# Two graph layers on one core: TensorE's small matmul groups put next to each other

## The chip, the core and the metric

The kernel runs on one NeuronCore of a Trainium2 chip. TensorE multiplies matrices into PSUM (eight banks here), VectorE, ScalarE and GpSimd work element by element, and SyncE issues all DMAs. Each engine runs its own instructions in the order of its program; semaphores make one engine wait for another. The metric is the time of one execution on the device in microseconds (us), the median over runs.

## What is computed

128 graphs of 64 nodes with 384 features each go through two attention layers, each with a residual and a layer norm. `x` is 128x64x384 in float32, `adj` says which nodes are linked.

```python
# layer 0: masked attention with 6 heads of 64
q, k, v = heads(x @ Wq + bq), heads(x @ Wk + bk), heads(x @ Wv + bv)
probs = softmax(q @ k.T / 8 + where(adj, 0, -9e15))
x1 = layernorm(x + (probs @ v) @ Wf + bf)
# layer 1: additive attention with 12 heads of 32
h = x1 @ W                                   # per head
logit = tanh(h) @ w_src + (tanh(h) @ w_dst).T
a = softmax(where(adj, leaky_relu(logit, 0.2), -999))
f = elu(a @ h + b)
gate = sigmoid(x1 @ H_w.T + H_b)
out = layernorm(x1 + gate * f + (1 - gate) * x1)
```

## The kernel before

The 8192 nodes are cut into 32 chunks of 256 (four graphs). The chunks run through a pipeline of five stages, written by hand: in step T chunk T is in stage 0 (queries, keys, values, scores, first softmax), chunk T-1 in stage 1 (probabilities times values, output projection, first layer norm to x1), T-2 in stage 2 (x1 transposed, h, tanh, terms, gate), T-3 in stage 3 (logits, second softmax, a), T-4 in stage 4 (a times h, elu, gate, z, second layer norm). x_low and x_high of chunk T+1 run in step T too. Steps T = 0 to 5 are unrolled, T = 6 to 29 are a loop of twelve rounds of two steps, T = 30 to 36 are unrolled again. Each engine has a function `step` in which its pieces of all stages stand in the order in which it runs them, under `if on(k)` (is there a chunk T-k). Nothing else sets the order.

A float32 product is made of three products of rounded halves (`product`, L715 to L717), so each chunk needs the high and the low half of x, x1 and the first layer's context: ScalarE writes the high halves (xh, x1h, ch), GpSimd or VectorE the low ones (xl on GpSimd L401, x1l on GpSimd L418, cl on VectorE L650).

TensorE's step, before: query and key products (L715, xh with wq and wk; the logits L765 come behind the first third), transposes of x1 (L731) into banks 2 and 3, value product, transposes of the first layer's probabilities s (L787) into banks 2 and 3, scores (L796), probabilities times values (L810, "values" below), the w1 product of x1 (h), transposes of z into banks 6 and 7, transposes of h, the wf product, terms (L841), three gate products (hw) with a group of transposes of a behind each of the first two (banks 4 and 5, then 6 and 7), and a times h (L868). "Small groups" are the transposes, scores, values, terms and a times h; "products" are the wide ones.

Names used in what follows, with their lines:

- VectorE: elu L604, minus_x1 L607, gated L612, plus_x1 L616 (writes z), no_edge L621, leaky L625 (two halves, each the maximum of a logit and 0.2 of it), mask1 L627, max1 L630, edge_bias L589 (the mask as a number, from a byte tile), sum1 L635 and L653, scores out L641, max0 L645, ctx_low L650, recip1 L656, first_probs1 L658 (first half of a times the reciprocal of its sum; both inputs in SBUF), statistics of z L662 and L665, residual L596, x1 L689.
- GpSimd: sub1 L414 and L421, x1_low L418, x_low L401, sub0 L426, second_probs1 L429 (the second half of a), inverse standard deviation of z L407 and L409 (a power) and its shift L434 and L436, all four 128x2, probs0 L439, xb L447.
- ScalarE: el L493 and L496, q and k L502 and L503, 0.2 of the logits L481, x1h L515, x1T L518, v L523, p0T L528, x_high L469, ch L537, exp1 L473, h L544, exp0 L547, tanh L552, result L557, terms L562, gate L567, p1T L573.

z lies in banks 6 and 7 from its transposes until ScalarE's result has read it, so the second a group waits for both halves of the result (`s_res`):

```python
if g == 0:
    wait_apart(pe, *last(T, on, (s_p1a, 3, 1, 1)), *last(T, on, (s_p1b, 3, 1, 1)),
               *last(T, on, (s_s0_sb, 0, 2, 2), (s_lrelu, 3, 2, 1)))
else:
    wait_apart(pe, *last(T, on, (s_res, 4, 2, 2), (s_cl, 1, 2, 2)))
flipped(4 + 2 * g, lambda j: a1[:, j, g * P:(g + 1) * P], J1).then_inc(s_t1, 1)
```

`last(T, on, uses)` takes the first of its uses whose chunk exists.

Of the kernel before, what the change touches and what calls it, by code (L numbers as in the profile page):

```python
# [6 lines left out]
def graph_attention_pair(nc, x_tok, x_feat, adj_heads, adj_nodes, wq, bq, wk, bk, wv, bv, wf, bf,  # L7
# [48 lines left out]
    with ctx:  # L56
# [313 lines left out]
        def _(pool):  # L370
# [26 lines left out]
            def input_low(T, par, on, k):  # L397
                i = (par + k) % 2
                wait(pool, s_xh, T, on, k, 1, 1)
                wait(pool, s_v, T, on, k + 2, 2, 2)  # L400
                pool.tensor_tensor(xl[i][:, :, :], xt[i][:, :, :], xh[i][:, :, :].bitcast(F32),  # L401
                                   ALU.subtract).then_inc(s_xl, 1)

            def inverse_std(T, on, k, s_moments, s_eps, s_done, n, eps):

                wait(pool, s_moments, T, on, k, 2, 2)
                pool.tensor_tensor(ve[n][:, :], mv[n][:, :, 1], eps, ALU.add).then_inc(s_eps, 1)  # L407
                wait(pool, s_eps, T, on, k, 1, 1)
                pool.tensor_tensor(rstd[n][:, :], ve[n][:, :], power[:, :], ALU.pow).then_inc(s_done, 1)  # L409

            def step(T, par, on):
                if on(3):
                    wait(pool, s_max1, T, on, 3, 2, 1)
                    pool.tensor_tensor(a1_part(0), a1_part(0), stat1(0, 0), ALU.subtract).then_inc(s_sub1, 1)  # L414
                if on(2):
                    wait(pool, s_x1t_sb, T, on, 2, 2, 2)
                    wait(pool, s_gate, T, on, 3, 3, 3)
                    pool.tensor_tensor(x1l[:, :, :], x1T[par][:, :, :], x1h[:, :, :].bitcast(F32), ALU.subtract).then_inc(s_x1l, 1)  # L418
                if on(3):
                    wait(pool, s_max1, T, on, 3, 2, 2)  # L420
                    pool.tensor_tensor(a1_part(1), a1_part(1), stat1(0, 1), ALU.subtract).then_inc(s_sub1, 1)  # L421
                if on(-1):
                    input_low(T, par, on, -1)
# [3 lines left out]
                if on(3):  # L427
                    wait(pool, s_rec1, T, on, 3, 2, 2)
                    pool.tensor_tensor(a1_part(1), a1_part(1), stat1(2, 1), ALU.mult).then_inc(s_p1b, 1)  # L429
                if on(4):  # L430
                    inverse_std(T, on, 4, s_mv2, s_ve2, s_rstd2, 1, eps_last[:, :])
                    wait(pool, s_rstd2, T, on, 4, 1, 1)
                    wait(pool, s_res, T, on, 5, 2, 2)
                    pool.tensor_tensor(ve[1][:, :], mv[1][:, :, 0], rstd[1][:, :], ALU.mult).then_inc(s_mean2, 1)  # L434
                    wait(pool, s_mean2, T, on, 4, 1, 1)
                    pool.tensor_tensor(shift[:, :], zero[:, :], ve[1][:, :], ALU.subtract).then_inc(s_shift2, 1)  # L436
# [3 lines left out]
                if on(1):  # L440
                    inverse_std(T, on, 1, s_mv, s_ve, s_rstd, 0, eps_first[:, :])
# [8 lines left out]
            input_low(-1, 1, lambda k: k == -1, -1)  # L450
# [3 lines left out]
        def _(act):  # L454
# [10 lines left out]
            def input_high(T, par, on, k):  # L465
                i = (par + k) % 2
                wait_dma(act, s_x_in, T, par, on, k)
                wait(act, s_v, T, on, k + 2, 2, 2)
                act.activation(xh[i][:, :, :], xt[i][:, :, :], ACT.Copy).then_inc(s_xh, 1)  # L469

            def exp1(T, on, part):
                wait(act, s_sub1, T, on, 3, 2, part + 1)
                act.activation(a1_part(part), a1_part(part), ACT.Exp).then_inc(s_exp1, 1)  # L473

            def leaky(T, on):

                if on(3):
                    for part in range(2):
                        wait(act, s_logit, T, on, 3, 2, part + 1)
                        wait(act, s_t1, T, on, 4, 2, 2)  # L480
                        act.activation(a1_half(part), logits(part), ACT.Copy, scale=ALPHA).then_inc(s_slope, 1)  # L481

            input_high(-1, 1, lambda k: k == -1, -1)
# [4 lines left out]
            def step(T, par, on):  # L488
                if on(4):
                    for g in range(G):  # L490
                        wait(act, s_pv1, T, on, 4, 1, 1)
                        wait(act, s_u1, T, on, 5, 2, 2)
                        act.activation(tokens_of(el, g), six(bank[2 + g]), ACT.Relu,  # L493
                                       bias=b1_neg[:, :], scale=-1.0).then_inc(s_neg, 1)
                    wait(act, s_neg, T, on, 4, 2, 2)
                    act.activation(el[:, :, :], el[:, :, :], ACT.Exp, scale=-1.0).then_inc(s_el, 1)  # L496
                if on(0):
                    for m in range(KT):
                        wait(act, s_qk, T, on, 0, 3, m + 1)
                        wait(act, s_s0, T, on, 1, 1, 1)  # L500
# [3 lines left out]
                        if m == 0:  # L504
                            leaky(T, on)
# [23 lines left out]
                if on(3):  # L529
                    exp1(T, on, 0)  # L530
# [373 lines left out]
```

## Time and profile before

| | |
|---|---|
| median of three runs | 1004.43 us (1002.65 to 1004.71) |
| the profiled execution | 1002.98 us, its span 1001.2 us |
| TensorE matmuls, busy | 907.4 us (91%) |
| TensorE weight loads, beside them | 817.9 us (82%) |
| VectorE | 757.6 us (76%) |
| ScalarE | 626.1 us (63%) |
| GpSimd | 504.9 us (50%) |
| TensorE's granted clock, mean | 0.967 of 2.4 GHz |

The page shows shares of busy time, TensorE's granted clock in slices, the chain of work that ended last, and the costliest groups. The timelines show each engine's instructions in order of time, with the idle time before an instruction and who ended it. A matmul's length there includes its way through the array; what one costs is the distance from its start to the next one's. The slices show the clock at nine tenths or more of its full level in all but the last four.

### The profile page before, as it was taken

How to read it: one execution, taken by the hardware profiler on the slowest of the kernel's cores; microseconds unless marked ns; L12 is line 12 of the kernel's file. 1: busy time of each engine (PE TensorE's matmuls, PEld its weight loads, DVE VectorE, ACT ScalarE, POOL GpSimd, SP SyncE). 2: the span in 40 equal slices, each digit the busy share in tenths (PEclk: the TensorE clock that was granted, in tenths of full speed). 3: DMA queues.
4: the chain of work that ended last, by engine and by line, in shares of the span. 5: the costliest groups of instructions: out<-in, count | busy, mean ns of one | idle time of the engine just before them, and what ended most of it. 6: DMA issues, size and time to landing. Idle time of an engine off the chain costs nothing. (4 is left out here: it accounts for less than half of the span.)

```text
span 1001.2 us, 33245 instructions
## 1 busy us (share of the span) xinstructions
PE 907.4 (91%) x13094; PEld 817.9 (82%) x13094; DVE 757.6 (76%) x1229; ACT 626.1 (63%) x1256; POOL 504.9 (50%) x467
## 2 busy tenths in 40 slices
PE   4799999999999999999999999999999999996541
PEld 4788988988889888888888898888988888885431
DVE  2446887887888778778887787788878778887653
ACT  4345676666666666666666666666766666665442
POOL 3445554456655454565555446655444466543221
PEclk9999999999999999999999999999999999997775
DMA  7201111111011111111111111111111111000000
GB/s 202 81 22 38 39 57 55 56 55 46 27 35 54 54 54 54 54 34 38 36 54 54 54 54 54 32 39 36 54 54 54 54 54 33 24 6 23 23 21 32
DMA packets 51613, 47.39 MB, mean 47 GB/s; under 512 B 18800, under 2 KB 51440, under 8 KB 51568
## 3 DMA queue, kind: packets, MB, share of 16 engines
q1 hardware_dynamic: 51568, 46.76, 15.6%
q8 instruction: 32, 0.52, 0.2%
q14 instruction: 13, 0.11, 0.0%
HBM read 32.58 MB, written 14.16 MB: 47 GB/s over the span
## 5 line engine op out<-in xcount | busy, mean ns | idle before, releaser
L414 POOL TENSOR_TENSOR a<-a,st 128x768 f32<-128x768 f32 x32 | 47.2, 1476 | 314.7 <-DVE st L630 314.7
L715 PE MATMUL pair<-xh,wq_hi 128*128 128x256 f32 x288 | 87.4, 303 | 20.4 <-POOL xl L401 14.4
L502 ACT ACTIVATE qT<-pair,bq_col 128x256 f32<-128x256 f32 x96 | 45.6, 475 | 93.0 <-PE pair L717 93.0
L689 DVE TENSOR_SCALAR x<-y,mv,rstd 128x384 f32<-128x384 f32 x64 | 74.1, 1197 | 34.6 <-POOL rstd L409 34.6
L557 ACT ACTIVATE res<-pair,shift,rstd 128x384 f32<-128x384 f32 x64 | 39.5, 668 | 91.8 <-POOL shift L436 91.8
L715 PE MATMUL pair<-x1h,hw_hi 128*128 128x256 f32 x288 | 90.0, 313 | 0.0
L604 DVE SCALAR_TENSOR_TENSOR u<-el,b_neg,pair 128x384 f32<-128x384 f32 x64 | 36.4, 611 | 61.9 <-ACT el L496 61.9
L715 PE MATMUL pair<-xh,wk_hi 128*128 128x256 f32 x288 | 80.9, 281 | 0.0
L716 PE MATMUL pair<-xl,wq_hi 128*128 128x256 f32 x288 | 80.8, 281 | 0.0
L717 PE MATMUL pair<-xh,wq_lo 128*128 128x256 f32 x288 | 80.8, 280 | 0.0
L716 PE MATMUL pair<-xl,wk_hi 128*128 128x256 f32 x288 | 80.6, 280 | 0.0
L715 PEld LDWEIGHTS pair<-xh,wq_hi 128*128 128x128 f32 x288 | 54.4, 189 | 32.1 <-issue 28.7
L717 PE MATMUL pair<-xh,wk_lo 128*128 128x256 f32 x288 | 80.6, 280 | 0.0
L716 PE MATMUL pair<-x1l,hw_hi 128*128 128x256 f32 x288 | 80.2, 278 | 0.0
L717 PE MATMUL pair<-x1h,hw_lo 128*128 128x256 f32 x288 | 79.9, 278 | 0.0
L429 POOL TENSOR_TENSOR a<-a,st 128x768 f32<-128x768 f32 x32 | 67.8, 2119 | 23.2 <-DVE st L656 23.2
L715 PE MATMUL pair<-w_hi,x1h 128*128 128x384 f32 x192 | 69.9, 364 | 9.4 <-POOL x1l L418 9.4
L627 DVE COPY_PREDICATED_SCALAR a<-no_edge,masked_val 128x768 f32 x64 | 69.7, 1089 | 7.5 <-issue 2.6
L401 POOL TENSOR_TENSOR xl<-xt,xh 128x768 fp32r<-128x768 f32 x32 | 60.2, 1882 | 29.6 <-ACT xh L469 28.7
L715 PE MATMUL pair<-wf_hi,ch 128*128 128x384 f32 x192 | 69.0, 360 | 2.0 <-issue 2.0
L715 PEld LDWEIGHTS pair<-x1h,hw_hi 128*128 128x128 f32 x288 | 54.0, 187 | 17.4 <-DVE y L596 11.5
L715 PE MATMUL pair<-wv_hi,xh 128*128 128x384 f32 x192 | 68.0, 354 | 0.0
(129 smaller groups left out, 3111.1 us busy)
## 6 DMA issues: line engine op xcount, KB each, us to landing
xt<-x_feat SPq DMA_DIRECT2D x32, 384.0 KB, 3.4
xtok<-x_tok SPq DMA_DIRECT2D x32, 384.0 KB, 4.0
out<-res SPq DMA_DIRECT2D x32, 384.0 KB, 2.5
terms_scratch<-terms SPq DMA_DIRECT2D x96, 16.0 KB
adj<-adj_heads SPq DMA_DIRECT2D x32, 32.0 KB, 3.1
adj<-adj_nodes SPq DMA_DIRECT2D x64, 16.0 KB, 3.1
sum_left<-terms_scratch SPq DMA_DIRECT2D x64, 12.0 KB
sum_right<-terms_scratch SPq DMA_DIRECT2D x32, 24.0 KB
```

What stands on the lines that cost most here:

```text
L401: pool.tensor_tensor(xl[i][:, :, :], xt[i][:, :, :], xh[i][:, :, :].bitcast(F32), ALU.subtract).then_inc(s_xl, 1)
L414: pool.tensor_tensor(a1_part(0), a1_part(0), stat1(0, 0), ALU.subtract).then_inc(s_sub1, 1)
L429: pool.tensor_tensor(a1_part(1), a1_part(1), stat1(2, 1), ALU.mult).then_inc(s_p1b, 1)
L502: act.activation(qT[:, m, :], b[:, 0:C], ACT.Identity, bias=bq_col[:, m:m + 1]).then_inc(s_qk_sb, 1)
L557: act.activation(res[par][:, g, :].rearrange("p (f h n) -> p h f n", h=2, n=N), rows_of(g), ACT.Identity, bias=shift[:, g:g + 1], scale=rs ...
L604: dve.scalar_tensor_tensor(tokens_of(u, g), tokens_of(el, g), b1_neg1[:, :], six(bank[2 + g]), ALU.add, ALU.max).then_inc(s_u1, 1)
L627: dve.copy_predicated(a1[:, j, :], no_edge[:, :].unsqueeze(1).broadcast_to([P, J1 // 2, C]), masked_val[:, :].unsqueeze(2).broadcast_to([P ...
L689: dve.tensor_scalar(x1[:, g, :], y[:, g, :], mv[0][:, g, 0:1], rstd[0][:, g:g + 1], ALU.subtract, ALU.mult).then_inc(s_x1, 1)
L715: pe.matmul(out_ap, lh, rh, start=(k == 0), stop=False)
L716: pe.matmul(out_ap, lh, rl, start=False, stop=False)
L717: mm = pe.matmul(out_ap, ll, rh, start=False, stop=(k == KT - 1))
```

## The change

TensorE: the transposes of the first layer's probabilities stand right behind those of x1, ahead of the value product, and write banks 6 and 7 instead of 2 and 3; scores and values so follow the value product together. Both groups of transposes of a stand behind the terms, ahead of all three gate products. The waits move with the groups: the probabilities' transposes now wait for the second leaky half (`s_lrelu`) of the same step, which values waited for.

The other engines' pieces are cut into named functions, and their orders follow. On VectorE, no_edge comes first; leaky(0) and gated, mask1(0), leaky(1), max1(0), plus_x1 alternate; edge_bias moves from behind max1 to behind ctx_low; first_probs1 moves from behind recip1 to between the two residuals; sum0 and recip0 move to the step's end. On ScalarE, x_high moves up to behind the 0.2 of the logits, p0T's halves move around x1T and v, p1T's four copies stand ahead of the three gates. On GpSimd, only the inverse standard deviation of y moves ahead of probs0. No instruction on data is added or taken away, and all have the sizes they had.

TensorE, from the terms to the end of a step in the unrolled part behind the loop, before (`thT,w_terms` are the terms, `x1h,hw_hi` and `x1h,hw_lo` the first and last kind of a gate product, `p1T,h` is a times h):

```order
L841 MATMUL pair<-thT,w_terms 32x256 x3
...
L717 MATMUL pair<-x1h,hw_lo 128x256
L731 MATMUL pair<-ident,a 128x64 x12
L715 MATMUL pair<-x1h,hw_hi 128x256
...
L731 MATMUL pair<-ident,a 128x64 x12
...
L868 MATMUL pair<-p1T,h 32x64 x48
```

and now:

```order
L1002 MATMUL pair<-thT,w_terms 32x256 x3
L893 MATMUL pair<-ident,a 128x64 x24
L877 MATMUL pair<-x1h,hw_hi 128x256
...
L879 MATMUL pair<-x1h,hw_lo 128x256
L1027 MATMUL pair<-p1T,h 32x64 x48
```

The two groups of twelve have become one of 24 ahead of the first gate product.

VectorE, from edge_bias to the first residual of a step behind the loop, before (`bias_m` is edge_bias, `cl` is ctx_low, `st` and `a` belong to the second softmax, `s_0` and `st_0` to the first):

```order
L589 TENSOR_SCALAR bias_m<-adj 128x256
L635 TENSOR_REDUCE st<-a 128x12
L641 SCALAR_TENSOR_TENSOR s_0<-pair,bias_m 128x384 x2
L645 TENSOR_REDUCE st_0<-s_0 128x12
L650 TENSOR_TENSOR cl<-pair,ch 128x6x64 x2
L653 TENSOR_REDUCE st<-a 128x12
L656 RECIPROCAL st<-st 128x12 x2
L658 TENSOR_TENSOR a<-a,st 128x768
L662 BN_STATS ln<-pair 128x6 x2
L665 BN_AGGR mv<-ln 128x2 x2
```

and now:

```order
L683 SCALAR_TENSOR_TENSOR s_0<-pair,bias_m 128x384
L706 TENSOR_TENSOR cl<-pair,ch 128x6x64
L690 TENSOR_REDUCE st_0<-s_0 128x12
L706 TENSOR_TENSOR cl<-pair,ch 128x6x64
L675 TENSOR_SCALAR bias_m<-adj 128x256
L764 TENSOR_REDUCE st<-a 128x12
L769 RECIPROCAL st<-st 128x12
L807 BN_STATS ln<-pair 128x6 x2
L812 BN_AGGR mv<-ln 128x2 x2
L713 TENSOR_TENSOR y<-pair,xb 128x384
L774 TENSOR_TENSOR a<-a,st 128x768
```

Edge_bias (L675) now stands right ahead of the second sum of a (L764), and first_probs1 (L774) behind the statistics of z and the first residual.

The diff of TensorE's step, whole but for lines in between:

```diff
                 if on(2):
                     wait_apart(pe, *last(T, on, (s_x1, 2, 2, 2)),
-                               *last(T, on, (s_u1, 4, 2, 2), (s_terms_lo, 3, 1, 1), (s_t0_sb, 2, 2, 2)))
+                               *last(T, on, (s_u1, 4, 2, 2), (s_terms_lo, 3, 1, 1)))
                     flipped(2, lambda i: x1[:, i % G, i // G * P:(i // G + 1) * P], KT * G).then_inc(s_x1t, 1)
+                if on(1):
+                    wait_apart(pe, *last(T, on, (s_p0, 1, 1, 1)), *last(T, on, (s_lrelu, 3, 2, 2), (s_cl, 2, 2, 2)))
+                    for i in range(2 * J0):
+                        for c in range(2):
+                            r, j = slice(c * N, (c + 1) * N), i % J0
+                            mm = pe.transpose(bank[6 + c][:, i * N:(i + 1) * N], s0[prev][r, i // J0, j * P:(j + 1) * P], ident[r, r])
+                    mm.then_inc(s_t0, 1)
...
-                if on(1):
-                    wait_apart(pe, *last(T, on, (s_p0, 1, 1, 1)), *last(T, on, (s_x1t_sb, 2, 2, 2)))
...
-                            mm = pe.transpose(bank[2 + c][:, i * N:(i + 1) * N], s0[prev][r, i // J0, j * P:(j + 1) * P], ident[r, r])
-                    mm.then_inc(s_t0, 1)
...
-                    wait_apart(pe, *last(T, on, (s_v_sb, 1, 2, 2)), *last(T, on, (s_t0_sb, 1, 2, 2)),
-                               *last(T, on, (s_lrelu, 3, 2, 2), (s_cl, 2, 2, 2)))
+                    wait_apart(pe, *last(T, on, (s_v_sb, 1, 2, 2)), *last(T, on, (s_t0_sb, 1, 2, 2)))
...
+                if on(3):
+                    wait_apart(pe, *last(T, on, (s_p1a, 3, 1, 1)), *last(T, on, (s_p1b, 3, 1, 1)),
+                               *last(T, on, (s_s0_sb, 0, 2, 2), (s_lrelu, 3, 2, 1)))
+                    flipped(4, lambda j: a1[:, j, 0:P], J1).then_inc(s_t1, 1)
+                    wait_apart(pe, *last(T, on, (s_res, 4, 2, 2), (s_cl, 1, 2, 2)))
+                    flipped(6, lambda j: a1[:, j, P:2 * P], J1).then_inc(s_t1, 1)
                 for m in range(KT):
...
-                    if on(3) and m < G:
```

GpSimd's new step, whole; VectorE's, from its first to its last moved piece:

```diff
+            def step(T, par, on):
+                sub1(T, par, on, 0)
+                x1_low(T, par, on)
+                sub1(T, par, on, 1)
+                x_low(T, par, on)
+                sub0(T, par, on)
+                second_probs1(T, par, on)
+                z_inverse_std(T, par, on)
+                z_shift(T, par, on)
+                y_inverse_std(T, par, on)
+                probs0(T, par, on)
+                biased_x(T, par, on)
...
+                missing_edges(T, par, on)
+                elu(T, par, on, 0)
+                elu(T, par, on, 1)
+                minus_x1(T, par, on)
+                leaky(T, par, on, 0)
+                gated(T, par, on)
+                mask1(T, par, on, 0)
+                leaky(T, par, on, 1)
+                max1(T, par, on, 0)
+                plus_x1(T, par, on)
+                mask1(T, par, on, 1)
+                max1(T, par, on, 1)
+                sum1(T, par, on, 0)
+                scores_out(T, par, on, 0)
+                recip1(T, par, on, 0)
+                scores_out(T, par, on, 1)
+                ctx_low(T, par, on, 0)
+                max0(T, par, on)
+                ctx_low(T, par, on, 1)
+                edge_bias(T, par, on)
+                sum1(T, par, on, 1)
+                recip1(T, par, on, 1)
+                z_stats(T, par, on, 0)
+                z_stats(T, par, on, 1)
+                z_moments(T, par, on, 0)
+                z_moments(T, par, on, 1)
+                residual(T, par, on, 0)
+                first_probs1(T, par, on)
+                residual(T, par, on, 1)
...
```

## Rows read from the trace of the kernel before

**Rows 1.** Timeline of TensorE: start us, length us, engine, line, out<-in, shapes, [idle before <-releaser]

```profile
504.99 0.38 PE L715 MATMUL pair<-xh,wq_hi 128*128 128x256 f32 x1 [0.37 <-issue]
...
533.38 0.39 PE L715 MATMUL pair<-xh,wq_hi 128*128 128x256 f32 x1
...
541.04 0.59 PE L731 MATMUL pair<-ident,x 64*128 64x64 f32 x12
541.55 0.44 PE L715 MATMUL pair<-wv_hi,xh 128*128 128x384 f32 x1
...
544.93 0.58 PE L787 MATMUL pair<-ident,s 64*128 64x64 f32 x12
...
546.68 0.93 PE L810 MATMUL pair<-p0T,v 64*64 64x64 f32 x48 [0.30 <-ACT p0T L528]
547.53 0.45 PE L715 MATMUL pair<-w_hi,x1h 128*128 128x384 f32 x1
...
551.13 0.59 PE L731 MATMUL pair<-ident,z 64*128 64x64 f32 x12 [0.20 <-DVE cl L650]
551.56 0.59 PE L731 MATMUL pair<-ident,h 64*128 64x64 f32 x12
...
555.42 0.63 PE L841 MATMUL pair<-thT,w_terms 128*32 128x256 f32 x6
...
558.97 0.59 PE L731 MATMUL pair<-ident,a 64*128 64x64 f32 x12
...
560.73 1.16 PE L868 MATMUL pair<-p1T,h 64*32 64x64 f32 x96
```

**Rows 2.** The same view in the third step, gate products and the next query product

```profile
71.12 0.38 PE L715 MATMUL pair<-x1h,hw_hi 128*128 128x256 f32 x1
...
74.29 0.28 PE L715 MATMUL pair<-xh,wq_hi 128*128 128x256 f32 x1
```

**Rows 3.** The same view of VectorE: an early operation, then the step of rows 1

```profile
27.79 1.03 DVE L589 TENSOR_SCALAR bias_m<-adj 128x256 f32<-128x256 uint8 x1
...
535.54 1.14 DVE L604 SCALAR_TENSOR_TENSOR u<-el,b_neg,pair 128x384 f32<-128x384 f32 x2 [1.43 <-ACT el L496]
...
539.94 0.95 DVE L625 TENSOR_TENSOR a<-a,pair 128x768 f32<-128x768 f32 x1
540.98 1.09 DVE L627 COPY_PREDICATED_SCALAR a<-no_edge,masked_val 128x768 f32 x1
...
546.12 0.43 DVE L589 TENSOR_SCALAR bias_m<-adj 128x256 f32<-128x256 uint8 x1
...
549.10 0.95 DVE L645 TENSOR_REDUCE st<-s 128x12 f32<-128x768 f32 x1
549.97 1.01 DVE L650 TENSOR_TENSOR cl<-pair,ch 128x384 fp32r<-128x384 f32 x2
...
552.02 0.95 DVE L658 TENSOR_TENSOR a<-a,st 128x768 f32<-128x768 f32 x1
```

**Rows 4.** The same view of ScalarE, same step

```profile
555.98 1.24 ACT L557 ACTIVATE res<-pair,shift,rstd 128x384 f32<-128x384 f32 x2 [2.73 <-POOL shift L436]
```

**Rows 5.** The same view of GpSimd, same step

```profile
544.57 1.83 POOL L418 TENSOR_TENSOR x1l<-x1T,x1h 128x768 fp32r<-128x768 f32 x1
...
547.97 1.87 POOL L401 TENSOR_TENSOR xl<-xt,xh 128x768 fp32r<-128x768 f32 x1
550.14 1.48 POOL L426 TENSOR_TENSOR s<-s,st 128x768 f32<-128x768 f32 x1 [0.30 <-DVE st L645]
552.19 2.12 POOL L429 TENSOR_TENSOR a<-a,st 128x768 f32<-128x768 f32 x1 [0.57 <-DVE st L656]
...
554.54 0.70 POOL L409 TENSOR_TENSOR rstd<-ve,power 128x2 f32<-128x2 f32 x1
```

**Rows 6.** TensorE's timeline, first product of the second step

```profile
28.72 0.39 PE L715 MATMUL pair<-xh,wq_hi 128*128 128x256 f32 x1 [1.44 <-POOL xl L401]
```

**Rows 7.** Busy time by stretch: from:to, length, PE PEld DVE ACT POOL, PEclk, DMA

```profile
45.00:46.00 1.00, 1.00 (x5) 1.00 (x4) 0.04 (x1) 0.84 (x1) 0.06 (x1) 0.50 0.86 253
```

More of the change, by code:

```diff
@@ L395, in _, with x_low, sub0 @@
             mark_rows(1)
[L397 to L423, printed above, removed]
+            def x_low(T, par, on, k=-1):
+                if on(k):
+                    i = (par + k) % 2
+                    wait(pool, s_xh, T, on, k, 1, 1)
+                    wait(pool, s_v, T, on, k + 2, 2, 2)
+                    pool.tensor_tensor(xl[i][:, :, :], xt[i][:, :, :], xh[i][:, :, :].bitcast(F32),
+                                       ALU.subtract).then_inc(s_xl, 1)
+            def sub0(T, par, on):
                 if on(0):
@@ new lines, in x1_low, with sub1 @@
+            def x1_low(T, par, on):
+                if on(2):
+                    wait(pool, s_x1t_sb, T, on, 2, 2, 2)
+                    wait(pool, s_gate, T, on, 3, 3, 3)
+                    pool.tensor_tensor(x1l[:, :, :], x1T[par][:, :, :], x1h[:, :, :].bitcast(F32), ALU.subtract).then_inc(s_x1l, 1)
+            def sub1(T, par, on, part):
+                if on(3):
+                    wait(pool, s_max1, T, on, 3, 2, part + 1)
+                    pool.tensor_tensor(a1_part(part), a1_part(part), stat1(0, part), ALU.subtract).then_inc(s_sub1, 1)
@@ L451, in _ @@
+            x_low(-1, 1, lambda k: k == -1)
             steps(pool, step)
@@ new lines, in result, with weights_high @@
+            def result(T, par, on, g):
+                if on(4):
+                    wait(act, s_shift2, T, on, 4, 1, 1)
+                    wait_dma(act, s_out, T, par, on, 6)
+                    act.activation(res[par][:, g, :].rearrange("p (f h n) -> p h f n", h=2, n=N), rows_of(g), ACT.Identity,
+                                   bias=shift[:, g:g + 1], scale=rstd[1][:, g:g + 1]).then_inc(s_res, 1)
+            def weights_high(T, par, on):
+                if on(0) and not on(1):
+                    for n in range(3, len(ORDER)):
+                        high_half(n)
@@ L484, in _ @@
+            x_high(-1, 1, lambda k: k == -1)
             high_half(2)
@@ L559, in step @@
[L559 to L573 removed]
+                below_zero(T, par, on, 0)
@@ new lines, in leaky, with mask1 @@
+            def leaky(T, par, on, part):
+                if on(3):
+                    wait(dve, s_slope, T, on, 3, 2, part + 1)
+                    dve.tensor_tensor(a1_half(part), a1_half(part), logits(part), ALU.max).then_inc(s_lrelu, 1)
+            def mask1(T, par, on, part):
+                if on(3):
+                    j = slice(part * J1 // 2, (part + 1) * J1 // 2)
+                    wait_apart(dve, *last(T, on, (s_lrelu, 3, 2, part + 1)), *last(T, on, (s_no_edge, 3, 1, 1)))
+                    dve.copy_predicated(a1[:, j, :], no_edge[:, :].unsqueeze(1).broadcast_to([P, J1 // 2, C]),
+                                        masked_val[:, :].unsqueeze(2).broadcast_to([P, J1 // 2, C])).then_inc(s_msk1, 1)
```

472 lines of the change are left out of this document (260 added, 212 removed).

## Prediction

> **What bounds the kernel now.** I read the busy line of the page first (TensorE is far ahead of the others), then TensorE's timeline of one full step, then those of VectorE, ScalarE and GpSimd in the same step. A step that runs all five stages (28 of them, T = 4 to 31, 24 of these in the loop) goes from one query product to the next: 533.38 - 504.99 = 28.39 us [rows 1]. In it TensorE stands idle twice, 0.30 before the first layer's values (for p0T) and 0.20 before the z transposes (for cl). Only the first is worth anything: the h transposes behind z wait for ScalarE's copy of h anyway, 4.03 after the w1 product began (547.53 to 551.56) [rows 1], so z starting 0.20 sooner moves nothing. Every second step adds 0.37 at the loop's jump (the idle time in the row at 504.99). TensorE is the bound; what counts is its own work and whatever it is made to wait for.
>
> All times below count from a step's first query product (533.38 = 0).
>
> **What TensorE's new order saves.** A group of 12 transposes between wide products takes 0.51 (541.04 to 541.55), one followed by another small group 0.43 (551.13 to 551.56) [rows 1], and the products beside it lose about 0.1 on each side. First half: the score transposes move to just behind those of x1, so the copy of p0T falls under the value product and its 0.30 goes; with the joined x1 group and the end of the scores about 0.1 more. Second half: from the terms to the last product takes 560.73 - 555.42 = 5.31 now. In the new order it is terms 0.47, transposes 0.43 and 0.51, then three gate products in a row, 74.29 - 71.12 = 3.17 where an early step has them so [rows 2], and 0.09 to enter the next small group: 4.67. So 0.42 + 0.64 = 1.06 a step, 30 us in 28 steps, if no new wait comes. But the moved groups carry two waits that had slack where they stood.
>
> **The first wait: score transposes on the leaky maximum.** They now write the banks in which the second half of the logits stood, so they wait for leaky(1) of the same step. VectorE starts elu at 2.16 (behind exp of the last values; nothing moves that) and, right behind its 1.14, minus_x1 at 3.33 [rows 3]. Then come, in the new order, leaky(0), gated, mask1(0), leaky(1): 0.95 each and 1.09 for the mask, each starting 0.08 before its forerunner ends (549.10 + 0.95 against 549.97 [rows 3]). Leaky(1) starts at 7.0 and ends at 7.96; with about 0.15 for the signal the transposes start at 8.11. TensorE is there at 7.66 + 0.41 = 8.07. Cost 0.05 (0 to 0.3). The value product then starts at 8.63 and takes 3.38 (541.55 to 544.93); scores and values take 0.85 each (546.68 to 547.53) [rows 1]; the w1 product starts at 13.72 instead of 14.15.
>
> **The second wait: the a transposes on the result.** The second a group writes banks 6 and 7, where z lies until ScalarE has written both halves of the result. The result ends now at 555.98 + 1.24 = 557.22, or 23.84 [rows 4], and that group starts at 25.6: 1.7 of slack. In the new order TensorE is there at 13.72 + 4.03 + 3.86 (551.56 to 555.42) + 0.47 + 0.43 = 22.51. So the result must come 1.3 earlier, or TensorE waits. Its path: ctx_low, max0, ctx_low, edge_bias, sum1(1), recip1(1) on VectorE; second_probs1, the inverse standard deviation and the shift on GpSimd; the result on ScalarE.
>
> The first layer's values start at 12.87, and the first half of ch is there about 1.5 later: ctx_low(0) 14.4, max0 14.86 (half of the 0.93 to the next but one [rows 3]) to 15.8, ctx_low(1) 15.73, edge_bias 16.2. On GpSimd meanwhile, sub1(0) ends at about 11.05, if plus_x1 (8.76 to 9.72, two SBUF inputs) holds it as first_probs1 holds second_probs1 (below). Then x1_low 1.83, sub1(1) 1.48, x_low 1.87 [rows 5], each 0.05 before the last one's end: sub0 starts at 16.03, its maximum ready since 15.9. Thus **edge_bias arrives 0.15 to 0.2 behind sub0**. Rows show what that costs. Now, edge_bias starts at 546.12 under x1_low, which runs to 546.40, and ends at 546.55, 0.15 after it [rows 3, 5]; early on it started at 27.79 under x_low, took 1.03 and ended at 28.82 [rows 3], when the product that waits for x_low had just started, at 28.72 [rows 6]. It cannot run beside a GpSimd operation that began first. In the new place it ends at 17.5 + 0.15 = 17.66 instead of 16.4. Behind it on VectorE are sum1(1) (to 18.53) and recip1(1) (to 18.78), and GpSimd's second_probs1 waits for them: start 18.86.
>
> The reverse case is second_probs1 itself: 2.12, each time with first_probs1 beside it (552.02 + 0.95), where sub0 of the same shape takes 1.48 [rows 3, 5]. GpSimd loses 0.64 while VectorE works on two SBUF tensors. The change moves first_probs1 behind residual(0), so second_probs1 should take 1.48 and end at 20.33. But first_probs1 then starts at about 20.6 (w1 13.72, h 17.75, wf 18.27, its first half there 1.9 later, residual 0.44), in the middle of the small GpSimd operations (1.67 from the end of second_probs1 to the result: 555.98 - 552.19 - 2.12). No row shows a 128x2 GpSimd operation beside such a VectorE one. Bounds: 0, and the 0.64 of second_probs1, or 0.85 if first_probs1 first waits out the 0.70 of the power [rows 5] and then holds the operations behind it. I take 0.65 to 0.85, from the row nearest in kind, second_probs1: same instruction, same engine. The result then starts at 22.65 to 22.85 and ends 1.24 later; with 0.12 for the signal the second a group starts at 24.0 to 24.2, 1.5 to 1.7 late.
>
> The Trainium skill, SBUF — State Buffer, "Who interferes with whom", states this as a rule: a VectorE instruction with two SBUF inputs, or one in a mode that uses both ports, contends with a GpSimd instruction that reads SBUF, and the one that issues first keeps the port for its whole length. The trace agrees for wide operations (2.12 against 1.48). By that rule the small ones are held too, which is the 1.5 to 1.7; without it the wait would be 0.85.
>
> **The sum.** Second a group at 24.1, + 0.51 + 3.26 = 27.87 for the last product, against 560.73 - 533.38 = 27.35 now [rows 1]: +0.52 a step (0.42 to 0.62), +14.6 in 28. The jump's 0.37, twelve times, may shrink, since the sequencer is no longer held right before the last group: 0 to -4.4, I take -2.2. Early steps: x_high moves ahead of the later query copies, so x_low is ready before the second step's product, which now waits 1.44 for it [rows 6]; with the p0T wait and the gates in a row in T = 2 and 3, less what follows late anyway, I take -2 (-4 to 0). The last four steps: first_probs1 sits before GpSimd's small operations there too, +1 (0 to +3). Together +11.4. The profiled execution took 1002.98 and the median of the three runs is 1004.43, so 1014.4 to 1015.9; forecast **1015**.
>
> **Rivals.** *The result comes in time* (the other side, 0.15): x_low ends after 16.2 instead of 16.08, so edge_bias gets in at its end, as now under x1_low. Sum1(1) then starts at 16.6, the result at 20.9 to 21.7, and the second a group waits 0 to 0.5: 0.5 to 1.0 saved a step, 14 to 28, with the other terms 17 to 31: 972 to 987. It decides at 0.15 to 0.2 us between the arrivals of two engines. *Small operations aren't held* (0.18): wait 0.85, last product at 23.36 + 0.51 + 3.26 = 27.13, -0.22 a step, -6 and -3 from the rest: 990 to 1000. *A tie* (0.07) between this and the forecast, the hold being partial: 1002 to 1006. *The clock falls* (0.10): terms, a group, 1.6 idle and a group make 3 us of small work and idle time. After the second step's scores and values and a wait for cl, the granted clock was 0.50 from 45 to 46, the lower level, 1.2 GHz, with TensorE fully busy [rows 7]. The three gate products would take about 3 more at that level; one step in four gives +20: 1020 to 1040. Against it: that is the only such stretch ahead of the last steps, and in the steps between them waits of 0.2 to 0.4 leave the clock alone. *The forecast*: 0.50, 1007 to 1021.
>
> **How the numbers follow.** Faster 0.15 + 0.18 = 0.33; same (within 0.2%, 2 us, about what a measurement of this kernel can tell) 0.07; slower 0.50 + 0.10 = 0.60. The range 988 to 1026 leaves out the first rival and most of the clock's, and takes in the rest, some 0.8.
>
> **What would show it.** In the changed kernel's profile: no idle time before the first layer's values; edge_bias over 1 us long with sub0 beside it; second_probs1 at 1.48; a small GpSimd operation, or first_probs1, stretched by the other; 1.5 idle before the second a group, released by the result; a step of 28.9. It is wrong if edge_bias takes 0.2 to 0.5 and the a groups start without idle time: then steps of 27.4 to 27.9.

## The result and the profile after

The changed kernel takes **1009.47 us** (median of 7 runs, 1007.29 to 1012.01) against 1003.24 for the kernel before, run beside it (7 runs, 1001.49 to 1004.93). The ratio is 1.0059, 95% interval 1.0042 to 1.0076: slower by 0.6%. The forecast was slower, at 1015, with 988 to 1026 as its range. The profiled execution took 1009.75, its span is 1008.0; that of the kernel before is 1001.2, so 6.8 us have to be found. One run in this document, the profiled one of the last experiment (1033.03 us), is counted as slow and stands outside its kernel's median and ratio.

Page of the changed kernel, head, and the busy line:

```profile
span 1008.0 us, 33466 instructions
...
PE 893.5 (89%) x13094; PEld 815.0 (81%) x13094; DVE 728.1 (72%) x1229; ACT 622.1 (62%) x1256; POOL 525.5 (52%) x467
```

Groups by line and shape of the same kernel (line, engine, operation, out<-in, shapes, count | busy us, mean ns of one | idle us before them and what ended it): edge_bias, the power of the second normalisation, and TensorE's a transposes.

```profile
L675 DVE TENSOR_SCALAR bias_m<-adj 128x256 f32<-128x256 uint8 x32 | 40.7, 1272 | 0.0
...
L893 PE MATMUL pair<-ident,a 64*128 64x64 f32 x768 | 37.1, 232 | 42.0 <-ACT res L604 34.8 <-DVE a L774 7.1
...
L453 POOL TENSOR_TENSOR rstd<-ve,power 128x2 f32<-128x2 f32 x32 | 35.1, 1097 | 2.5
```

These three rows hold most of the story. Edge_bias takes 1272 ns on average; in the kernel before it is 478, and 0.43 us in the step of [rows 3]. The power takes 1097 on average, where it took 0.70 [rows 5]. And the a transposes stand idle for 34.8 us until ScalarE's result is there; in the kernel before, the same view has 1.7 us for that wait:

```profile
L731 PE MATMUL pair<-ident,a 64*128 64x64 f32 x768 | 38.2, 233 | 9.0 <-POOL a L429 7.2 <-ACT res L557 1.7
...
L589 DVE TENSOR_SCALAR bias_m<-adj 128x256 f32<-128x256 uint8 x32 | 15.3, 478 | 0.0
```

TensorE's timeline (start us, length us, engine, line, out<-in, shapes, [idle before <-releaser]): the first products of T = 4 and 5, the step T = 18 from 502.09, then T = 19 from 530.08:

```profile
100.80 0.38 PE L877 MATMUL pair<-xh,wq_hi 128*128 128x256 f32 x1
...
127.94 0.38 PE L877 MATMUL pair<-xh,wq_hi 128*128 128x256 f32 x1
...
502.09 0.38 PE L877 MATMUL pair<-xh,wq_hi 128*128 128x256 f32 x1 [0.42 <-issue]
...
514.69 0.88 PE L971 MATMUL pair<-p0T,v 64*64 64x64 f32 x48
...
523.95 0.59 PE L893 MATMUL pair<-ident,a 64*128 64x64 f32 x12
...
525.18 0.59 PE L893 MATMUL pair<-ident,a 64*128 64x64 f32 x12 [0.65 <-ACT res L604]
525.70 0.38 PE L877 MATMUL pair<-x1h,hw_hi 128*128 128x256 f32 x1
...
530.08 0.38 PE L877 MATMUL pair<-xh,wq_hi 128*128 128x256 f32 x1
...
552.03 0.59 PE L893 MATMUL pair<-ident,a 64*128 64x64 f32 x12
...
554.10 0.59 PE L893 MATMUL pair<-ident,a 64*128 64x64 f32 x12 [1.48 <-ACT res L604]
554.62 0.56 PE L877 MATMUL pair<-x1h,hw_hi 128*128 128x256 f32 x1
...
561.03 0.38 PE L877 MATMUL pair<-xh,wq_hi 128*128 128x256 f32 x1 [0.37 <-issue]
```

There is not one kind of step but three. T = 4 takes 127.94 - 100.80 = 27.14, with no wait at all: 1.25 less than the 28.39 of the kernel before [rows 1]. T = 18 takes 530.08 - 502.09 = 27.99: from the first a group to the first gate product 525.70 - 523.95 = 1.75 go by, where 0.89 do without a wait (first experiment), so the second a group waited 0.86. In T = 19 it is 554.62 - 552.03 = 2.59, a wait of 1.70. Counted over the 28 full steps on this timeline: 3 without a wait (T = 4, 5 and 31), 7 with 0.86, 18 with 1.5 to 1.7. The values at 514.69 have no idle time before them, where 0.30 stood [rows 1].

VectorE in T = 4, 18 and 19: edge_bias (L675) and first_probs1 (L774):

```profile
116.68 0.28 DVE L675 TENSOR_SCALAR bias_m<-adj 128x256 f32<-128x256 uint8 x1
...
518.13 1.32 DVE L675 TENSOR_SCALAR bias_m<-adj 128x256 f32<-128x256 uint8 x1
...
522.39 0.97 DVE L774 TENSOR_TENSOR a<-a,st 128x768 f32<-128x768 f32 x1
...
546.22 1.47 DVE L675 TENSOR_SCALAR bias_m<-adj 128x256 f32<-128x256 uint8 x1
...
550.48 0.95 DVE L774 TENSOR_TENSOR a<-a,st 128x768 f32<-128x768 f32 x1
```

GpSimd in the same steps: sub0 (L409), second_probs1 (L446) and the power (L453):

```profile
116.72 1.58 POOL L409 TENSOR_TENSOR s<-s,st 128x768 f32<-128x768 f32 x1
...
517.83 1.47 POOL L409 TENSOR_TENSOR s<-s,st 128x768 f32<-128x768 f32 x1
520.65 1.48 POOL L446 TENSOR_TENSOR a<-a,st 128x768 f32<-128x768 f32 x1 [1.35 <-DVE st L769]
...
522.36 0.70 POOL L453 TENSOR_TENSOR rstd<-ve,power 128x2 f32<-128x2 f32 x1
...
546.07 1.47 POOL L409 TENSOR_TENSOR s<-s,st 128x768 f32<-128x768 f32 x1
548.89 1.48 POOL L446 TENSOR_TENSOR a<-a,st 128x768 f32<-128x768 f32 x1 [1.35 <-DVE st L769]
...
550.60 1.39 POOL L453 TENSOR_TENSOR rstd<-ve,power 128x2 f32<-128x2 f32 x1
```

Read the two together. In T = 4 edge_bias starts 0.04 **before** sub0 and takes 0.28; sub0 takes 1.58. In T = 18 and 19 it starts 0.30 and 0.15 **after** sub0 and lasts until 0.15 behind sub0's end (546.07 + 1.47 against 546.22 + 1.47). That makes sum1(1), recip1(1) and second_probs1 late. Then the same contest is held a second time: in T = 18 the power starts 0.03 before first_probs1 and takes 0.70, in T = 19 it starts 0.12 after it and takes 1.39. Two races within 0.3 us, and each step's wait follows from how they end.

Granted clock (after the length, the busy time of PE, PEld, DVE, ACT and POOL with counts, then PEclk): the gate products of T = 18 and of T = 19, and terms and a groups ahead of the latter.

```profile
525.70:528.97 3.27, 3.27 (x30) 3.15 (x27) 2.17 (x7) 2.05 (x5) 0.89 (x2) 1.00 0.42 135
554.62:559.49 4.87, 4.87 (x30) 4.75 (x27) 2.79 (x9) 2.06 (x5) 2.31 (x3) 0.65 0.32 101
551.47:554.62 3.15, 1.67 (x32) 1.08 (x31) 1.39 (x4) 1.90 (x5) 0.90 (x3) 1.00 0.00 0
```

In T = 19 the three gate products take 4.87 instead of 3.27, at a mean granted clock of 0.65: a part of them ran at the lower level, 1.2 GHz. Ahead of them TensorE had been busy 1.67 of 3.15 us. Four of the 28 steps have this (T = 19, 22, 23 and 29), all among the 18 long waits.

### The profile page after: what moved, and what is told of

It is laid out like the page before. It is cut to its first block, busy times and chain, and to the rows that moved or that the text cites. A ratio compares the mean times of both kernels' runs of the same rounds, so it can differ in the third digit from the quotient of the medians.

```text
span 1008.0 us, 33466 instructions
## 1 busy us (share of the span) xinstructions
PE 893.5 (89%) x13094; PEld 815.0 (81%) x13094; DVE 728.1 (72%) x1229; ACT 622.1 (62%) x1256; POOL 525.5 (52%) x467
## 4 chain that ended last, share of the span: by engine, by line
PE 38%; issue 26%; POOL 26%; DVE 5%; ACT 3%; POOLq 0%; ACTq 0%; DMA 0%; SPq 0%; DVEq 0%
PE pair L877 11%; PE pair L879 9%; PE pair L878 9%; POOL a L441 6%; POOL xl L403 3%; POOL xb L422 3%; PE pair L893 3%; POOL rstd L453 3%; POOL s L409 3%; POOL a L446 2%; DVE st L695 2%; ACT res L604 2%; POOL x1l L436 1%; PE pair L1027 1%; POOL rstd L430 1%
## 5 line engine op out<-in xcount | busy, mean ns | idle before, releaser
L781 DVE SCALAR_TENSOR_TENSOR u<-el,b_neg,pair 128x384 f32<-128x384 f32 x64 | 36.4, 611 | 105.0 <-ACT el L598 105.0
L877 PE MATMUL pair<-x1h,hw_hi 128*128 128x256 f32 x288 | 86.8, 302 | 0.0
L879 PE MATMUL pair<-x1h,hw_lo 128*128 128x256 f32 x288 | 83.5, 290 | 0.0
L878 PE MATMUL pair<-x1l,hw_hi 128*128 128x256 f32 x288 | 83.5, 290 | 0.0
L893 PEld LDWEIGHTS pair<-ident,a 64*128 64x128 f32 x768 | 29.8, 141 | 57.9 <-issue 57.9
L568 ACT ACTIVATE gate<-pair,hb_half 128x256 f32<-128x256 f32 x96 | 45.6, 475 | 50.1 <-PE pair L879 50.1
L893 PE MATMUL pair<-ident,a 64*128 64x64 f32 x768 | 37.1, 232 | 42.0 <-ACT res L604 34.8
L428 POOL TENSOR_TENSOR ve<-mv,eps_first 128x2 f32<-128x2 f32 x32 | 6.2, 195 | 126.9 <-DVE mv L723 126.9
L764 DVE TENSOR_REDUCE st<-a 128x12 f32<-128x768 f32 x64 | 60.6, 948 | 13.0 <-ACT a L580 12.9
```

The lines of the kernel that those rows point to most:

```text
L568: act.activation(gate[par][:, m, :], bank[1 - m % 2][:, 0:C], ACT.Tanh, bias=hb_half[:, m:m + 1], scale=0.5).then_inc(s_gate_sb, 1)
L764: dve.tensor_reduce(stat1_out(1, part), a1_part(part), AX.X, ALU.add).then_inc(s_sum1, 1)
L781: dve.scalar_tensor_tensor(tokens_of(u, g), tokens_of(el, g), b1_neg1[:, :], six(bank[2 + g]), ALU.add, ALU.max).then_inc(s_u1, 1)
L877: pe.matmul(out_ap, lh, rh, start=(k == 0), stop=False)
L878: pe.matmul(out_ap, lh, rl, start=False, stop=False)
L879: mm = pe.matmul(out_ap, ll, rh, start=False, stop=(k == KT - 1))
```

## Experiments

The theory after this reading: two collisions between VectorE and GpSimd, one of edge_bias with sub0 and one of first_probs1 with the small operations, make the result late, and TensorE's new order has no slack for it. The rivals: the result is late by its own path wherever edge_bias stands; the joined groups or the lower clock cost the time by themselves; edge_bias waits for something other than GpSimd.

### Edge_bias moved to where GpSimd is idle

```diff
@@ vector, step
                 ctx_low(T, par, on, 1)
-                edge_bias(T, par, on)
                 sum1(T, par, on, 1)
...
                 terms_low(T, par, on)
+                edge_bias(T, par, on)
                 sum0(T, par, on)
```

> The changed kernel with edge_bias moved behind terms_low, to a place where GpSimd has nothing to do; nothing else. Theory (two collisions): edge_bias waiting out sub0 is what makes the result late in the loop, and only then does first_probs1 come level with GpSimd's power. Without it every step looks like T = 4 of the changed kernel, where edge_bias took 0.28 and the step 27.13: 100.8 before T = 4, 28 x 27.13, 12 x 0.4 for the jump and 97.9 behind give a span of 963, a median of about 965 (958 to 972); the second a group waits for nothing, the power takes 0.70 in every step and the gates never take 4.9. Rival 1 (the result is late by its own path, whichever place edge_bias has): the wait of 0.86 stays, steps of 28.0, 988 to 992. Rival 2 (the lower clock or the joined groups cost the time, not the waits): above 1000.

Measured: 967.67 us (966.41 to 970.68), ratio to the kernel before 0.9649 (0.9633 to 0.9665). The groups of the three rows above, and the a groups of T = 18 on TensorE's timeline:

```profile
L893 PE MATMUL pair<-ident,a 64*128 64x64 f32 x768 | 32.1, 231 | 11.0 <-DVE a L774 7.1 <-ACT res L604 3.9
...
L453 POOL TENSOR_TENSOR rstd<-ve,power 128x2 f32<-128x2 f32 x32 | 22.4, 699 | 2.5
...
L675 DVE TENSOR_SCALAR bias_m<-adj 128x256 f32<-128x256 uint8 x32 | 9.0, 280 | 0.0
```

```profile
509.14 0.96 PE L893 MATMUL pair<-ident,a 64*128 64x64 f32 x24
510.03 0.38 PE L877 MATMUL pair<-x1h,hw_hi 128*128 128x256 f32 x1
```

Edge_bias takes 280 ns every time, the power 699, the two a groups run as one row of 24 transposes, 0.89 to the first gate product, and the wait for the result shrinks from 34.8 to 3.9 (those in the last steps). Steps take 27.13, with some 0.55 more for a loop jump, and none has slow gate products. One instruction of 0.28 us, moved eleven places later, is worth 42 us of 1009: the whole loss and all of the gain behind it. Both rivals that put the cost elsewhere fall. This version beats both kernels.

### First_probs1 later, edge_bias left in its place

```diff
@@ vector, step
                 residual(T, par, on, 0)
-                first_probs1(T, par, on)
                 residual(T, par, on, 1)
+                first_probs1(T, par, on)
```

> The changed kernel with first_probs1 moved behind the second residual, so that it can't start before GpSimd's small operations are through; edge_bias stays where it meets sub0. Theory: edge_bias still takes 1.3 to 1.5, the power takes 0.70 in every step and never 1.3 to 1.4, and the wait of 1.69 before the second a group is gone; but first_probs1 now ends about 22.85 after the step's start, 1.0 to 1.1 behind TensorE's arrival, so the first a group waits for it: steps of 28.2 and 0.4 for the jump, 994 to 998 in all (988 to 1003). Rival (something else stretches the power): it still takes 1.3 to 1.4 in more than half of the steps, and the time is 1008 or more, with both waits.

Measured: 1000.41 us (998.54 to 1001.61), ratio 0.9975 (0.9964 to 0.9987): 2.4 above the expected 994 to 998, inside the wider range.

```profile
L675 DVE TENSOR_SCALAR bias_m<-adj 128x256 f32<-128x256 uint8 x32 | 40.9, 1278 | 0.0
...
L893 PE MATMUL pair<-ident,a 64*128 64x64 f32 x768 | 32.0, 229 | 41.0 <-issue 30.0 <-DVE a L774 7.1 <-ACT res L604 3.9
...
L453 POOL TENSOR_TENSOR rstd<-ve,power 128x2 f32<-128x2 f32 x32 | 22.4, 700 | 2.5
```

The power takes 0.70 in all 32 chunks, with edge_bias still blocked, so it was first_probs1 that stretched it. The second a group no longer waits; the first one does, for first_probs1 itself (1.07 in a step; the view puts these 30.0 us down to "issue"). The loop's steps are alike, 28.20 to 28.31 without the jump. Together with T = 18 of the changed kernel, where edge_bias alone was blocked and the wait was 0.86, that separates the two collisions: first_probs1 makes the difference between waits of 0.86 and 1.70, edge_bias the first 0.86.

### The a groups back between the gate products

```diff
@@ tensor, step (ScalarE's copies likewise)
-                if on(3):
-                    ... flipped(4, ...) ... flipped(6, ...)
                 for m in range(KT):
                     if on(2):
...
+                    if on(3) and m == 0: flipped(4, ...)
+                    if on(3) and m == 1: flipped(6, ...)
```

> The changed kernel with TensorE's two a groups, and ScalarE's copies of them, back between the gate products as in the kernel before: the first half of TensorE's change alone, with VectorE's and GpSimd's new orders. Theory: edge_bias still takes 1.3 to 1.5 and the power is still held in some steps, but the second a group is due at 24.9 and the result is there by 23.0 or 23.9, so neither collision costs anything: steps of 27.13 + 0.61 = 27.74, 0.4 a jump, 981 in all (975 to 988). Rival (the first half costs as much as it saves, since the score transposes now wait for the second leaky maximum): 998 to 1006.

Measured: 983.53 us (983.21 to 985.77), ratio 0.9819 (0.9802 to 0.9835).

```profile
L675 DVE TENSOR_SCALAR bias_m<-adj 128x256 f32<-128x256 uint8 x32 | 39.6, 1238 | 0.0
...
L893 PE MATMUL pair<-ident,a 64*128 64x64 f32 x768 | 38.2, 233 | 8.9 <-DVE a L774 7.1 <-ACT res L604 1.8
...
L453 POOL TENSOR_TENSOR rstd<-ve,power 128x2 f32<-128x2 f32 x32 | 35.9, 1121 | 2.5
```

Both collisions are there, as long as in the changed kernel (1238 and 1121 ns), and they cost nothing: the wait for the result is 1.8 us in all. The loop's steps take 27.62 to 27.74 without a jump (median 27.70). So the first half of TensorE's change gains 19 us alone, with the other engines' new orders, and a blocked instruction costs only what the slack behind it can't take. The rival, that the wait for the second leaky maximum eats the first half's gain, falls.

### The a groups joined in the kernel before

```diff
@@ tensor, step of the kernel before (ScalarE: p1T copies ahead of the gates)
+                if on(3):
+                    ... flipped(4, ...) ... flipped(6, ...)
                 for m in range(KT):
                     if on(2):
...
-                    if on(3) and m < G:
-                        ... flipped(4 + 2 * g, ...)
```

> The kernel before with its two a groups moved right behind the terms (ScalarE copies them before the gates): the second half of TensorE's change alone, in the old orders of VectorE and GpSimd. Theory: the result ends at 23.84 as before, TensorE is ready for the second a group at 23.0 and starts it at 23.96, a wait of 0.9; last product at 27.7 instead of 27.35, steps of 28.75 and 0.4 a jump, 1013 in all (1008 to 1019). Rival (three gate products in a row give their 0.61 a step without a wait): 984 to 988.

Measured: 1015.86 us (1014.25 to 1018.34), ratio 1.0129 (1.0112 to 1.0146). One step's two a groups on TensorE's timeline:

```profile
535.88 0.59 PE L732 MATMUL pair<-ident,a 64*128 64x64 f32 x12
537.26 0.59 PE L732 MATMUL pair<-ident,a 64*128 64x64 f32 x12 [0.79 <-ACT res L557]
```

Start to start they take 1.38 instead of 0.43, a wait of 0.95 (0.9 expected), in nearly every step, and the rival without a wait falls. The second half loses 13 us in the old orders, where second_probs1 still takes 2.12 under first_probs1 [rows 5]. Placed next to each other the small groups save 0.57 a step on TensorE (27.70 with the a groups apart in the third experiment, 27.13 with them joined in the first), and the wait that they carry takes back more. With edge_bias out of the way the same half is worth 983.53 - 967.67 = 15.9 us.

### Edge_bias in a form that uses one port

The output of this kernel differs in one thing: the first layer's bias for missing edges is -1 instead of -9e15, since this form of the instruction has no second arithmetic step. The slices and the semaphore are left out of the lines.

```diff
-dve.tensor_scalar(bias_m[i], adj[i], 1.0, NEG, ALU.subtract, ALU.mult)
+dve.tensor_scalar(bias_m[i], adj[i], 1.0, None, ALU.subtract, ALU.add, accum_out=edge_sum)
```

> The changed kernel with edge_bias where the change put it, but in the form of tensor_scalar that also sums its output (a 128x1 sum that nobody reads), which leaves out the multiplication of the bias by 9e15: missing edges of the first layer get -1 instead of -9e15. The order, the place and the tile stay. Theory: the plain form of edge_bias takes both of VectorE's SBUF ports, one of them GpSimd's, and that is why it waits out sub0; this form is said to take one, so it runs beside sub0 in 0.4 to 0.5 and its sum in 0.1 to 0.2, sum1(1) starts 0.2 to 0.4 later than in the run with edge_bias moved, the second a group waits 0 to 0.2, steps of 27.1 to 27.4: 966 to 976 in all. Rival 1 (edge_bias waits because it comes to GpSimd's data or because any VectorE work of this kind waits for a running GpSimd operation, whatever ports it uses): it takes 1.3 to 1.5 as before, 1008 to 1012. Rival 2 (a wait for the adjacency's transfer): also 1008 to 1012.

Measured: 984.57 us (983.69 to 986.28), ratio 0.9812 (0.9796 to 0.9829), 8.6 above the range expected. VectorE, then GpSimd, in one step:

```profile
538.98 0.41 DVE L676 TENSOR_SCALAR_CACHE_REDUCE bias_m<-adj 128x256 f32<-128x256 uint8 x1
...
543.26 0.95 DVE L775 TENSOR_TENSOR a<-a,st 128x768 f32<-128x768 f32 x1
```

```profile
538.85 1.47 POOL L410 TENSOR_TENSOR s<-s,st 128x768 f32<-128x768 f32 x1
...
543.44 0.81 POOL L462 TENSOR_TENSOR shift<-zero,ve 128x2 f32<-128x2 f32 x1
```

Here edge_bias starts 0.13 behind sub0, at the very spot where it was blocked, and takes 0.41; sub0 keeps its 1.47. So it is not GpSimd's running operation as such, nor the adjacency's transfer, that blocks the plain form, but the form. (The sum came in and the second arithmetic step went out together; which of the two frees the instruction was not separated.) The time missed because sum1(1) and what follows come up to 0.4 later than with edge_bias moved, and first_probs1 then starts 0.18 ahead of the **last** small operation, the shift: 0.81 instead of 0.19, and a wait of 0.56 on TensorE in 24 steps, 13.4 of the 16.9 us between this version and the one with edge_bias moved. The theory had left out this third place of the same collision.

### The two VectorE moves in the kernel before

In this kernel's code `mask0` is edge_bias; the comments are added here.

```diff
@@ vector, step of the kernel before
-                if on(-1): mask0(T, par, on, -1)      # ahead of sum1(0)
...
+                if on(-1): mask0(T, par, on, -1)      # behind the second ctx_low
...
-                    dve.tensor_tensor(a1_part(0), ...) # first_probs1, behind the reciprocals
...
+                    dve.tensor_tensor(a1_part(0), ...) # between the two residuals
```

> The kernel before with the two VectorE operations where the change put them (edge_bias behind the second ctx_low, first_probs1 behind the first residual); TensorE, ScalarE and GpSimd in the old order. Theory: both collisions come here too (edge_bias 0.8 to 1.5 under sub0, the power held in some steps), the result ends at 24.0 to 24.7 instead of 23.84, but the second a group isn't due before 25.6, so they cost nothing: 1001 to 1005. Rival (the collisions cost their length in any order, by VectorE's or GpSimd's own chain): 0.8 to 1.7 in 28 steps, 1025 to 1050.

Measured: 1006.59 us (1005.84 to 1006.77), ratio 1.0035 (1.0022 to 1.0047): 1.6 above the range expected. VectorE, GpSimd and ScalarE in one step (first product at 534.44):

```profile
551.96 0.86 DVE L589 TENSOR_SCALAR bias_m<-adj 128x256 f32<-128x256 uint8 x1
...
556.54 0.95 DVE L673 TENSOR_TENSOR a<-a,st 128x768 f32<-128x768 f32 x1
```

```profile
556.58 0.96 POOL L434 TENSOR_TENSOR ve<-mv,rstd 128x2 f32<-128x2 f32 x1 [0.16 <-POOL rstd L409]
```

```profile
557.93 1.24 ACT L557 ACTIVATE res<-pair,shift,rstd 128x384 f32<-128x384 f32 x2 [3.63 <-POOL shift L436]
...
560.77 0.89 ACT L573 ACTIVATE p1T<-pair 128x384 f32<-128x384 f32 x2
```

Both collisions come, now with the product of mean and deviation as the one that is held (0.96 instead of 0.2). The result ends at 557.93 + 1.24 - 534.44 = 24.73, 0.9 later than before [rows 4], and no a group waits for it. What I had left out: ScalarE's copies behind the result slip too. The second pair of p1T ends at 561.66, and the last product, which needs it, starts at 561.91, some 0.1 later than the gate products let it; steps are 0.1 longer. That is read from the trace, not tried. Against the 23 to 47 us of the rival the old order's slack takes nearly all.

### First_probs1 earlier

```diff
@@ vector, step
+                first_probs1(T, par, on)
                 residual(T, par, on, 0)
-                first_probs1(T, par, on)
                 residual(T, par, on, 1)
```

> The changed kernel with first_probs1 one place earlier, ahead of the first residual. Theory: it is then issued while second_probs1 runs, starts working when that ends, and GpSimd's small operations find it working in every step, not in 18 of 28: steps of 28.75 and 0.4 to 0.6 a jump throughout, seven more waits of 1.69 instead of 0.86 than in the changed kernel, about 1016 (1011 to 1022), with the lower clock in some steps. Rival (it isn't first_probs1 that stretches the power, or it gets by beside second_probs1): the power takes 0.70, the wait is 0.86 throughout, 988 to 996.

Measured: 1023.40 us (1017.67 to 1027.36), ratio 1.0196 (1.0152 to 1.0241), 1.4 above the range expected; the profiled run took 1033.03. VectorE and GpSimd in one step, then the gate products of the step before it:

```profile
538.52 1.30 DVE L774 TENSOR_TENSOR a<-a,st 128x768 f32<-128x768 f32 x1
```

```profile
538.97 0.91 POOL L451 TENSOR_TENSOR ve<-mv,eps_last 128x2 f32<-128x2 f32 x1
```

```profile
512.46:517.37 4.91, 4.91 (x31) 4.78 (x28) 2.78 (x9) 2.05 (x5) 2.36 (x3) 0.65 0.32 100
```

As expected first_probs1 is blocked until second_probs1 is done (1.30 instead of 0.95) and then holds the small operations in every step; it is the first of them, 0.91 instead of 0.20, and not the power, which takes 0.70. From T = 6 to 30 every step has the long wait. In the profiled run 14 of these 25 steps also have gate products of 4.9, where the changed kernel has 4: 14 x 1.6 makes 22 us, and 1033 less 22 is 1011, the low end of the forecast. Of the other three runs only times and mean granted clocks are on record, 1017.67 at 0.958, 1023.40 at 0.953 and 1027.36 at 0.949, against 0.944 in the profiled one. That fits a number of slow steps that differs from run to run; it was not counted there.

| kernel | us | ratio to before | edge_bias, mean ns | idle of the a groups for the result, us |
|---|---|---|---|---|
| changed | 1009.47 | 1.0059 | 1272 | 34.8 |
| edge_bias at an idle place | 967.67 | 0.9649 | 280 | 3.9 |
| first_probs1 later | 1000.41 | 0.9975 | 1278 | 3.9 (30.0 for first_probs1) |
| a groups between gates | 983.53 | 0.9819 | 1238 | 1.8 |
| before, a groups joined | 1015.86 | 1.0129 | 476 | 24.8 |
| edge_bias with one port | 984.57 | 0.9812 | 409 | 12.1 |
| before, both VectorE moves | 1006.59 | 1.0035 | 852 | 1.8 |
| first_probs1 earlier | 1023.40 | 1.0196 | 1271 | 39.9 |

## Why the prediction was right, and which terms were off

**The chain held link by link** where all of it came about, in T = 19, counted from 530.08. Edge_bias ends 0.15 behind sub0 (17.61; forecast 17.66). Second_probs1 starts at 18.81 and takes 1.48 (forecast 18.86 and 1.48), first_probs1 starts at 20.40 (20.6), and a small operation is held for 0.69 (0.65 to 0.85). The second a group starts at 24.02 (24.0 to 24.2). Moving edge_bias away took the whole chain with it; that is shown, not argued. One bound of the prediction fell: first_probs1 does not first wait out the power. In T = 18 it started 0.03 behind it and took 0.97, hardly more than without it (0.95).

**The term that was mis-sized is the second wait**, taken as 1.5 to 1.7 in all 28 steps, 45 us. From start to start it was 36.4 (the row's 34.8 is idle time and has 3.9 of the last steps in it). In 18 steps it was 1.5 to 1.7, in 7 it was 0.86, in 3 nothing. The prediction had these as rivals that would hold throughout: "small operations aren't held" came true in 7 steps (the power got in 0.03 ahead of first_probs1), "the result comes in time" in T = 4 and 5 (edge_bias 0.04 ahead of sub0); T = 31 has no edge_bias to run. The step that failed was to let a race that is decided by hundredths end the same way in every step. In T = 18 GpSimd and VectorE are further ahead of TensorE than in T = 19 (second_probs1 at 18.56 after the first product against 18.81), and T = 18 is one that TensorE enters 0.42 late from the loop's jump. The timelines of all steps agree: in the eleven steps behind a jump the power starts 20.25 to 20.28 after the first product, in the other steps from T = 6 to 30 at 20.34 to 20.54, and these all have the long wait. Of the eleven, seven have first_probs1 at 20.30 to 20.32 and the short wait, four (T = 14, 16, 22 and 26) at 20.22 to 20.24 and the long one. In the four, TensorE's products ahead of the logits took 2.23 or 2.24 instead of 2.31 or 2.32, and first_probs1 came as much sooner. So 0.08 on TensorE decides over 0.84 of wait. That is read from the timelines, not tried, and why those products take the one time or the other is open.

**TensorE's saving was undersized**: 1.06 a step forecast, 1.32 measured where nothing waits (medians of the loop's steps without a jump: 28.45 in the kernel before, 27.13 with edge_bias moved). The second half gave 27.70 - 27.13 = 0.57 against 0.64, with the third experiment's 27.70 between. The first gave 28.45 - 27.70 = 0.75 against 0.42: besides the 0.30 for p0T, five neighbouring groups gain 0.04 to 0.18 each by standing together, and 0.1 had been allowed for all of them. The wait on leaky(1) was small, as forecast.

**The lower clock** was given 3 us a time and one step in four, as a rival; it came in 4 steps at 1.6, some 6 us that the sum doesn't have. That it follows the long wait is supported by four traces: none of the steps without a wait or with one up to 1.1 (first, second and fourth experiment) has slow gate products, and 14 of 25 in the last experiment's profiled run have them. Why only some of the long waits lead to it is open.

**The rest.** The jump was to give back 2.2 and gave nothing (0.42 and 0.37 idle, 0.37 before). The early steps gave 3.0 instead of 2: T = 4 starts at 100.80, in the kernel before at 103.79; but in the version with edge_bias moved it starts at 103.78, so this gain isn't firm. From the first product of T = 31 to the end it is 125.4 against 124.1, +1.3 where +1.5 was forecast: T = 31 itself is 2.0 shorter, the last four steps (from the first product without a query) are 3.3 longer, 97.9 against 94.6. Why was not tried; the version with edge_bias moved has 98.5 there.

**The balance.** The 27 steps from T = 4 to 30 take 781.8 against 773.3, +8.5. In them are +36.4 for the wait and +6.4 for the clock, so the new order, its jumps included, saves 34.3; the version with edge_bias moved, which has neither wait nor slow products there, is 34.3 shorter in the same steps. Against the forecast's +11.4 the differences are, in us: -6.3 for the wait (36.4 instead of 27 x 1.58), +6.4 for the clock, -3.5 for saving and jump (34.3 instead of 27 x 1.06 + 2.2 = 30.8), -1.0 for the early steps and -0.2 from T = 31 on. That leads to +6.8, as measured.

So the sign came from the right cause. That the number lies within 5.5 us is in part luck: the forecast had 6.3 too much for the wait and 6.4 too little for the clock, and the two cancel.

## What to carry to other kernels

Before a group of work is moved up on the bounding engine, take the slack of every wait that it carries: here the old place had 1.7 us of slack, in which both collisions cost under 4 us (sixth experiment); without it the place of edge_bias decided over 42. Look which VectorE instructions have two SBUF inputs, or are long beside GpSimd and short without it like edge_bias, and stand them where GpSimd is idle. Where two engines meet within a tenth of a microsecond, expect both outcomes in one run and let the sum take a share of each.

## What the runs showed of the hardware

- **GpSimd's smallest operations are held as well.** A 128x2 operation beside a VectorE operation with two SBUF inputs of 128x768 took 0.91, 1.32 to 1.49, 0.96 and 0.81 us instead of 0.20, 0.70, 0.20 and 0.19, in four kernels and at all four places of the chain. It isn't enough that the two overlap: the power that began 0.03 ahead took 0.70, and first_probs1 behind it 0.97 instead of 0.95, so neither held the other. The Trainium skill, SBUF — State Buffer, "Who interferes with whom", gives the rule that whichever issues first keeps the shared ports for its whole instruction. The rows agree, down to 128x2, where the VectorE operation came first; where the 128x2 power came first they don't, since a hold for its whole 0.70 would have stretched first_probs1.
- **A single-input instruction can be the blocked one.** Edge_bias reads one uint8 tensor and writes f32; behind a running GpSimd operation it lasted until 0.15 after that one's end (0.28 became 1.3 to 1.6), and with its output summed as well it took 0.41 and 0.08 and ran beside the same operation. The same section of the Trainium skill says that tensor_scalar may enter a mode with two ports, except in the form that writes out its accumulator; the two forms here agree with both parts, though they also differ in the second arithmetic step.
- **The lower clock followed idle times of 1.35 to 1.56 between small groups**, in 4 of 18 cases in the profiled run of one kernel and 14 of 25 in that of another with the same order on TensorE: gate products of 4.87 instead of 3.27 at a mean granted clock of 0.65 (levels 1.2 and 2.4 GHz), back at the full level before the step's end.
